# Fields of the odd tiles loaded by GpSimd, 80 rows at once and 48 rows in small blocks

## Chip, cores and metric

The kernel runs on one core of a Trainium2 chip. The metric is the device time of one execution in microseconds. The kernel before took 686.77 us (median of three runs, 686.49 to 686.85). One further execution was taken with the hardware profiler; it took 686.68 us, and its trace spans 684.6 us.

## What is computed

`r_x` holds 2,048 samples of 32 fields with 64 numbers each (float32). For each of the 496 pairs of fields (i, j), i < j, there is a 64 x 64 matrix. The first field of the pair goes through the matrix, and the result is multiplied element by element with the second:

```python
xi = x[:, IDX_I]                                  # (2048, 496, 64)
xj = x[:, IDX_J]
out = jnp.einsum('bpe,pfe->bpf', xi, W) * xj      # (2048, 496, 64)
```

The output is 2048 x 496 x 64 x 4 bytes = 260 MB, the fields are 16.8 MB and the matrices 8.1 MB.

## The kernel before

**Tiles.** The samples are cut into 16 tiles of 128 samples, one sample to a partition. A row is one sample: 32 x 64 numbers, 8,192 bytes. The loops run over 8 rounds of an even and an odd tile. `x_sb` has two buffers of fields, buffer 0 for even tiles and buffer 1 for odd ones. The matrices (`w_sb`) are loaded once, in nine transfers, and stay.

**Steps.** A tile is worked in 39 steps. In each, TensorE multiplies up to eight pairs of each of two fields into PSUM (line 218), and VectorE multiplies the result with the second field of each pair and writes it to `staging` (lines 262 and 264). There are three PSUM slots, so TensorE waits on `drained`, which VectorE raises once a step.

**The next tile's fields.** TensorE needs the first fields transposed. Behind the steps 21, 25, 29 and 33 of a tile (`FLIPS`) it transposes four blocks of the next tile each time (line 187), and ScalarE copies them from PSUM to `left` (line 160). Ahead of the first of these, TensorE waits at line 225 until the next tile's fields have landed (`x_in`). They are loaded by one transfer of 128 rows that ScalarE issues at line 173; it waits only (line 172) until VectorE has finished the tile that used this buffer before. VectorE waits for the same semaphore at the start of a tile (line 240).

**Stores.** `staging` is a ring of 407 pairs. A tile leaves in six transfers that SyncE issues (line 141), each when its last step is done; each has 128 rows, of 15,616 to 28,160 bytes. VectorE writes a place of the ring only when the store that used it before has landed (line 248, `PLACE_FREE`). At the end SyncE waits for all stores (line 147).

**Queues.** Stores and matrices go through SyncE's DMA queue (q1 in the profile), the fields of tiles 1 to 15 through ScalarE's (q10). GpSimd only builds the identity matrix at the start. Both queues are served by the same 16 DMA engines.

Of the kernel before, what the change touches and what calls it, by code (L numbers as in the profile page):

```python
# [8 lines left out]
P = 128  # L9
N = 32  # L10
E = 64
# [3 lines left out]
SLOTS = 3  # L15
ROUND = 2
BATCH = 4
BATCHES = M // BATCH


# [10 lines left out]
def w_start(m):  # L31

    return sum(aligned(k) + 1 for k in range(m))
# [22 lines left out]
NSTEP = len(STEPS)  # L56
# [23 lines left out]
def place(odd, i):  # L80

    c = STORE_OF[i // 2]
    return PLACE[odd][c] + first_pair(i) - first_pair(2 * STORES[c][0])


def fields_kernel(nc, x, w, out):
    TILES = x.shape[0] // P
    ROUNDS = TILES // ROUND
    assert TILES % ROUND == 0 and ROUNDS >= 2
    x_rows = x.rearrange("b n e -> b (n e)")  # L90
    out_rows = out.rearrange("b p f -> b (p f)")

    with ExitStack() as ctx:  # L93
        def sb(name, shape, dt=F32):
            return ctx.enter_context(nc.sbuf_tensor(name, shape, dt))

        def sem(name):
            return ctx.enter_context(nc.semaphore(name))
# [3 lines left out]
        x_sb = sb("x_sb", [P, ROUND, N * E])  # L102
# [5 lines left out]
        turned = [ctx.enter_context(nc.psum_tensor(f"turned{k}", [P, BANK * E], F32)) for k in range(2)]  # L108

        w_in = [sem(f"w_in{c}") for c in range(len(W_CHUNKS))]  # L110
        x_in = [sem(f"x_in{k}") for k in range(ROUND)]
        ones_set = sem("ones_set")
        ident_set = sem("ident_set")
        flipped = sem("flipped")
# [2 lines left out]
        drained = sem("drained")  # L117
# [4 lines left out]
        def each_tile(eng, tile, to=None):  # L122

            with eng.Fori(0, ROUNDS if to is None else to) as i:
                for k in range(ROUND):
                    tile(ROUND * i + k, i, k)
# [23 lines left out]
        def _(pool):  # L150
# [2 lines left out]
            nc.gpsimd.affine_select(out=ident[:], in_=ident[:], compare_op=ALU.is_equal, fill=0.0, base=0,  # L153
                                    pattern=[[-1, P]], channel_multiplier=1).then_inc(ident_set, 1)

        @block.scalar
        def _(act):
            def copy_left(t, odd, b):
                act.wait_ge(flipped, t * BATCHES + b + 1)
                nc.scalar.copy(left[odd][:, b * BATCH:(b + 1) * BATCH, :].rearrange("p m b -> p (m b)"),  # L160
                               turned[b % 2][:, :]).then_inc(left_set, 1)

            for b in range(BATCHES):
                copy_left(0, 0, b)

            def tile(t, turn, odd, last=False):
                if last:

                    act.sem_inc(x_in[1 - odd], 16)
                else:  # L170

                    act.wait_ge(drained, SLOTS + t * NSTEP)
                    nc.scalar.dma_start(x_sb[:, 1 - odd, :], x_rows[bass.ds((t + 1) * P, P), :]
                                        ).then_inc(x_in[1 - odd], 16)
                for b in range(BATCHES):
                    copy_left(t + 1, 1 - odd, b)

            each_tile(act, tile, ROUNDS - 1)
            for k in range(ROUND):
                tile(TILES - ROUND + k, ROUNDS - 1, k, k == ROUND - 1)  # L180

        @block.tensor
        def _(pe):
            def flip(odd, b):
                for c in range(BATCH):
                    m = b * BATCH + c
                    done = nc.tensor.transpose(turned[b % 2][:, c * P:(c + 1) * P],  # L187
                                               x_sb[:, odd, 2 * m * E:(2 * m + 2) * E], ident[:])
                done.then_inc(flipped, 1)

            pe.wait_ge(ident_set, 1)
            pe.wait_ge(x_in[0], 16)
            for b in range(BATCHES):
                if b >= 2:

                    pe.wait_ge(left_set, b - 1)
                flip(0, b)

            def tile(t, turn, odd):
                w_seen, batch_seen = -1, -1  # L200
                for k, pieces in enumerate(STEPS):
                    slot = k % SLOTS

                    pe.wait_ge(drained, t * NSTEP + k + 1)
                    last_m = pieces[-1][0]
                    if odd == 0 and W_CHUNK_OF[last_m] > w_seen:
                        w_seen = W_CHUNK_OF[last_m]
                        pe.wait_ge(w_in[w_seen], 16)
                    if last_m // BATCH > batch_seen:
                        batch_seen = last_m // BATCH  # L210
                        pe.wait_ge(left_set, t * BATCHES + batch_seen + 1)
                    at = 0
                    for m, a, n, own in pieces:
                        for half, size in ((0, n + own), (1, n)):
                            if size:
                                rows = slice(half * E, (half + 1) * E)
                                col = (w_start(m) + a) * E
                                done = nc.tensor.matmul(products[slot][:, half, at * E:(at + size) * E],  # L218
                                                        left[odd][rows, m, :], w_sb[rows, col:col + size * E],
                                                        start=True, stop=True)  # L220
                        at += n + own
                    done.then_inc(multiplied, 1)
                    if k in FLIPS:
                        if FLIPS[k] == 0:
                            pe.wait_ge(x_in[1 - odd], 16 * (turn + odd + 1))

                        pe.wait_ge(left_set, (t + 1) * BATCHES + FLIPS[k] - 1)
                        flip(1 - odd, FLIPS[k])

            each_tile(pe, tile)  # L230

        @block.vector
        def _(dve):

            dve.sem_inc(drained, SLOTS)
            for of, c in sorted(CREDITS):
                dve.sem_inc(stored[of][c], 16)

            def tile(t, turn, odd):
                dve.wait_ge(x_in[odd], 16 * (turn + 1))  # L240
                for k, pieces in enumerate(STEPS):
                    slot = k % SLOTS
                    for m, a, n, own in pieces:
                        if a == 0:
                            for back, c in PLACE_FREE[odd].get(m, ()):
                                of = (odd - back) % 2
                                tiles = turn + (odd - back) // 2 + 1
                                dve.wait_ge(stored[of][c], 16 * (tiles + ((of, c) in CREDITS)))
                    dve.wait_ge(multiplied, t * NSTEP + k + 1)  # L249
                    at = 0  # L250
                    for m, a, n, own in pieces:
                        top, bottom = place(odd, 2 * m) * E, place(odd, 2 * m + 1) * E
                        if n:

                            begin = top + (1 + a) * E
                            dst = staging[:, begin:begin + n * E]
                            dst = bass.AP(dst.tensor, dst.offset, [list(dst.ap[0]), [bottom + a * E - begin, 2],
                                                                   [1, n * E]])
                            j = 2 * m + 2 + a
                            right = x_sb[:, odd, j * E:(j + n) * E]  # L260
                            right = bass.AP(right.tensor, right.offset, [list(right.ap[0]), [0, 2], [1, n * E]])
                            done = nc.vector.tensor_tensor(dst, products[slot][:, :, at * E:(at + n) * E], right, ALU.mult)  # L262
                        if own:
                            done = nc.vector.tensor_tensor(staging[:, top:top + E],  # L264
                                                           products[slot][:, 0, (at + n) * E:(at + n + 1) * E],
                                                           x_sb[:, odd, (2 * m + 1) * E:(2 * m + 2) * E], ALU.mult)
                        at += n + own
                    done.then_inc(drained, 1)

            each_tile(dve, tile)  # L270


# [27 lines left out]
```

## Time and profile before

| | |
|---|---|
| median of 3 runs | 686.77 us |
| the profiled execution: its own time | 686.68 us |
| its span in the trace | 684.6 us |
| bytes moved by DMA | 285.29 MB, mean 417 GB/s |
| busy: TensorE, VectorE | 591.9 us, 591.7 us |
| busy: ScalarE, GpSimd | 41.1 us, 0.7 us |
| stores (SyncE), issue to landing | 18.4 to 20.6 us (medians of the six sizes) |
| fields (ScalarE), issue to landing | 13.1 us (median of 15) |

"DMA share" is the mean over the 16 DMA engines of the time that their packets took. A packet's record overlaps the next one's a little, so that a stretch in which all engines work can read 1.01. A view of one stretch that reads 0.06 is one engine of sixteen. The profile does not name the engine of a packet.

### The profile page before, as it was taken

To read this page: it belongs to the slowest core of one execution; us is meant where nothing else is said; L and a number is where in the kernel's file an instruction comes from. 1 tells how busy PE (TensorE), PEld (TensorE's weight loads), DVE (VectorE), ACT (ScalarE), POOL (GpSimd) and SP (SyncE) were. 2 spreads that over 40 slices of the span, in tenths; PEclk is the share of its full clock that TensorE was granted. 3 is DMA by queue.
4 is the path that set the end of the run, shared out by engine and by line. 5 is a ranking of instruction groups with operands and counts; after the bars stand their busy time and mean duration, and the time that the engine had idled before them with its cause. 6 is when DMAs were issued, how large, how long until landed. Compare 5 with 4: busy or idle time off the path is not lost.

```text
span 684.6 us, 8644 instructions
## 1 busy us (share of the span) xinstructions
PE 591.9 (86%) x2800; PEld 255.4 (37%) x2800; DVE 591.7 (86%) x880; ACT 41.1 (6%) x69; POOL 0.7 (0%) x6
## 2 busy tenths in 40 slices
PE   6988979889799897998889988888979989799970
PEld 3352423434243343433444333342433434344330
DVE  3989979889799798998879988998979989799980
ACT  2010100001000010100001000010100101000010
POOL 0000000000000000000000000000000000000000
PEclk9999999999999999999989999999999999999995
DMA  8999999999999999999999999999999999999994
GB/s 364 419 428 428 432 430 435 422 435 425 425 436 421 431 430 421 434 419 435 428 389 431 412 435 413 436 431 421 437 406 397 430 429 416 417 404 422 429 430 183
DMA packets 17429, 285.29 MB, mean 417 GB/s; under 512 B 1936, under 2 KB 1936, under 8 KB 2832
## 3 DMA queue, kind: packets, MB, share of 16 engines
q1 hardware_dynamic: 15264, 269.49, 92.8%
q10 hardware_dynamic: 2160, 15.73, 5.4%
q8 instruction: 3, 0.05, 0.0%
q14 instruction: 2, 0.02, 0.0%
HBM read 25.17 MB, written 260.05 MB: 417 GB/s over the span
## 4 chain that ended last, share of the span: by engine, by line
DMA 63%; DVE 13%; issue 11%; PE 9%; DVEq 0%; SPq 0%
DMA out<-staging 62%; DVE staging L262 11%; PE products L218 9%; DVE staging L264 2%; PE turned L187 1%; DMA x_sb<-x 1%; DVEq L249 0%; SPq L141 0%; DVEq L93 0%
## 5 line engine op out<-in xcount | busy, mean ns | idle before, releaser
L262 DVE TENSOR_TENSOR staging<-products,x_sb 128x768 f32<-128x768 f32 (+6 forms) x624 | 573.3, 967 | 73.5 <-DMA out<-staging 48.9
L218 PE MATMUL products<-w_sb,left 64*128 64x384 f32 (+5 forms) x2528 | 555.2, 549 | 66.0 <-DVE staging L262 54.8
L218 PEld LDWEIGHTS products<-w_sb,left 64*128 64x128 f32 x2528 | 225.6, 192 | 365.8 <-DVE staging L262 232.1
L160 ACT COPY left<-turned 128x512 f32<-128x512 f32 x68 | 39.8, 585 | 619.3 <-PE turned L187 619.3
L264 DVE TENSOR_TENSOR staging<-products,x_sb 128x64 f32<-128x64 f32 x256 | 52.8, 211 | 0.0
L187 PE MATMUL turned<-ident,x_sb 128*128 128x128 f32 x272 | 45.8, 295 | 5.9 <-DMA x_sb<-x 5.9
L187 PEld LDWEIGHTS turned<-ident,x_sb 128*128 128x128 f32 x272 | 29.9, 145 | 42.3 <-issue 42.0
L160 ACT ACT_TABLE_LOAD x1 | 1.3, 1283 | 0.8 <-PEq L293 0.8
L153 POOL TENSOR_SCALAR_AFFINE_SELECT ident<-ident 128x128 f32<-128x128 f32 x1 | 0.3, 292 | 0.1
L151 POOL MEMSET ident<- 128x128 f32 x1 | 0.2, 204 | 0.3 <-POOLq L293 0.3
L293 POOL MEMSET const-bfloat16-1.0<- 128x1 bf16 x1 | 0.1, 102 | 0.0
L293 POOL MEMSET const-uint8-127<- 128x1 uint8 x1 | 0.1, 102 | 0.0
L293 POOL MEMSET const-float32-0.0<- 128x1 f32 x1 | 0.1, 99 | 0.3 <-issue 0.3
L293 POOL MEMSET const-float32-1.0<- 128x1 f32 x1 | 0.1, 99 | 0.0
## 6 DMA issues: line engine op xcount, KB each, us to landing
out<-staging SPq DMA_DIRECT2D x16, 3520.0 KB, 18.7
out<-staging SPq DMA_DIRECT2D x16, 3008.0 KB, 18.4
out<-staging SPq DMA_DIRECT2D x16, 2784.0 KB, 20.6
out<-staging SPq DMA_DIRECT2D x16, 2496.0 KB, 19.6
out<-staging SPq DMA_DIRECT2D x16, 2112.0 KB, 20.4
out<-staging SPq DMA_DIRECT2D x16, 1952.0 KB, 20.4
x_sb<-x ACTq DMA_DIRECT2D x15, 1024.0 KB, 13.1
w_sb<-w SPq DMA_DIRECT2D x2, 1152.0 KB, 20.9
```

The costliest lines, as they stand in the source:

```text
L151: nc.gpsimd.memset(ident[:], 1.0).then_inc(ones_set, 1)
L153: nc.gpsimd.affine_select(out=ident[:], in_=ident[:], compare_op=ALU.is_equal, fill=0.0, base=0, pattern=[[-1, P]], channel_multiplier=1). ...
L160: nc.scalar.copy(left[odd][:, b * BATCH:(b + 1) * BATCH, :].rearrange("p m b -> p (m b)"), turned[b % 2][:, :]).then_inc(left_set, 1)
L187: done = nc.tensor.transpose(turned[b % 2][:, c * P:(c + 1) * P], x_sb[:, odd, 2 * m * E:(2 * m + 2) * E], ident[:])
L218: done = nc.tensor.matmul(products[slot][:, half, at * E:(at + size) * E], left[odd][rows, m, :], w_sb[rows, col:col + size * E], start=Tr ...
L262: done = nc.vector.tensor_tensor(dst, products[slot][:, :, at * E:(at + n) * E], right, ALU.mult)
L264: done = nc.vector.tensor_tensor(staging[:, top:top + E], products[slot][:, 0, (at + n) * E:(at + n + 1) * E], x_sb[:, odd, (2 * m + 1) * ...
L293: nc = bacc.Bacc("TRN2", target_bir_lowering=False, num_devices=1)
```

## The change

The fields of the even tiles are loaded as before. Those of the odd tiles are issued by GpSimd, in its own loop over the rounds, behind the same wait on `drained`. Instead of one transfer of 128 rows there are 13: one with the rows 0 to 79, and for each of the six blocks of eight rows from 80 to 127 one with the first 128 columns (512 bytes of each row) and then one with the other 1,920 columns (7,680 bytes). All 13 raise `x_in[1]` by 16, so those who wait for an odd tile's fields wait for 208 more instead of 16.

```diff
+BLOCKS = range(80, P, 8)
+FIRST = 128
...
+        X_DONE = [16, 16 * (1 + 2 * len(BLOCKS))]
...
+            with pool.Fori(0, ROUNDS) as i:
+
+                pool.wait_ge(drained, SLOTS + 2 * i * NSTEP)
+                nc.gpsimd.dma_start(x_sb[0:BLOCKS[0], 1, :], x_rows[bass.ds((2 * i + 1) * P, BLOCKS[0]), :]
+                                    ).then_inc(x_in[1], 16)
+                for r in BLOCKS:
+                    for a, b in ((0, FIRST), (FIRST, N * E)):
+                        nc.gpsimd.dma_start(x_sb[r:r + 8, 1, a:b], x_rows[bass.ds((2 * i + 1) * P + r, 8), a:b]
+                                            ).then_inc(x_in[1], 16)
...
-                else:
+                elif odd:
 
                     act.wait_ge(drained, SLOTS + t * NSTEP)
-                    nc.scalar.dma_start(x_sb[:, 1 - odd, :], x_rows[bass.ds((t + 1) * P, P), :]
-                                        ).then_inc(x_in[1 - odd], 16)
+                    nc.scalar.dma_start(x_sb[:, 0, :], x_rows[bass.ds((t + 1) * P, P), :]).then_inc(x_in[0], 16)
...
-                            pe.wait_ge(x_in[1 - odd], 16 * (turn + odd + 1))
+                            pe.wait_ge(x_in[1 - odd], X_DONE[1 - odd] * (turn + odd + 1))
...
-                dve.wait_ge(x_in[odd], 16 * (turn + 1))
+                dve.wait_ge(x_in[odd], X_DONE[odd] * (turn + 1))
```

## Rows read from the trace of the kernel before

**Rows 1.** The page, parts 2 and 3: DMA in 40 slices, totals, queues.

```profile
DMA  8999999999999999999999999999999999999994
DMA packets 17429, 285.29 MB, mean 417 GB/s; under 512 B 1936, under 2 KB 1936, under 8 KB 2832
q1 hardware_dynamic: 15264, 269.49, 92.8%
q10 hardware_dynamic: 2160, 15.73, 5.4%
```

**Rows 2.** The chain that ended last, by engine.

```profile
DMA 63%; DVE 13%; issue 11%; PE 9%; DVEq 0%; SPq 0%
```

**Rows 3.** Stages: stretch, length, busy PE, PEld, DVE, ACT, POOL, clock, DMA share, GB/s.

```profile
112.00:193.00 81.00, 71.89 (x342) 31.44 (x340) 71.81 (x109) 4.68 (x8) 0.00 (x0) 0.96 1.01 429
355.00:438.00 83.00, 74.83 (x360) 31.11 (x356) 75.80 (x114) 4.68 (x8) 0.00 (x0) 0.98 1.00 420
519.00:528.00 9.00, 8.73 (x40) 3.04 (x38) 9.00 (x13) 0.00 (x0) 0.00 (x0) 1.00 0.91 387
```

**Rows 4.** The same view of the end of the kernel.

```profile
664.60:674.70 10.10, 0.00 (x0) 0.00 (x0) 0.59 (x3) 0.00 (x0) 0.00 (x0) 0.63 1.00 426
674.90:683.60 8.70, 0.00 (x0) 0.00 (x0) 0.00 (x0) 0.00 (x0) 0.00 (x0) 0.50 0.06 26
```

**Rows 5.** DMA packets of the stretch from 674.8 to 683.7 us.

```profile
DMA packets 14, 0.22 MB, mean 25 GB/s; under 512 B 2, under 2 KB 2, under 8 KB 2
q1 hardware_dynamic: 14, 0.22, 5.9%
```

**Rows 6.** Who waited for whom over the whole kernel.

```profile
DVE staging L262 <- DMA out<-staging: 48.9, 29, 3.0
DVE staging L262 <- PE products L218: 24.3, 21, 11.6
SPq L147 <- DMA out<-staging: 18.1, 4, 6.5
```

**Rows 7.** DMA packets while an odd tile's fields are loaded, 424.6 to 432.6 us.

```profile
DMA packets 286, 3.30 MB, mean 412 GB/s; under 512 B 32, under 2 KB 32, under 8 KB 32
q1 hardware_dynamic: 143, 2.26, 70.3%
q10 hardware_dynamic: 143, 1.04, 30.8%
```

**Rows 8.** DMA issues: names, issuer, count, KB each, median us to landing.

```profile
out<-staging SPq DMA_DIRECT2D x16, 1952.0 KB, 20.4
x_sb<-x ACTq DMA_DIRECT2D x15, 1024.0 KB, 13.1
x_sb<-x SPq DMA_DIRECT2D x1, 1024.0 KB, 4.9
```

**Rows 9.** Line 173: the load of the next tile's fields.

```profile
L173 ACTq DMA_DIRECT2D x_sb<-x x15: 364/365/387, 9.9 to 585.8; - x15
DMA to landing us min/median/max: 8.3/13.1/14.4
```

**Rows 10.** Instructions in order of time, from 420 us: start, us, instruction.

```profile
420.30 0.36 ACTq L173 DMA_DIRECT2D x_sb<-x  x1
428.35 4.08 DVE L262 TENSOR_TENSOR staging<-products,x_sb 128x1024 f32<-128x1024 f32 x4 [2.67 <-DMA out<-staging]
444.35 0.66 PE L187 MATMUL turned<-ident,x_sb 128*128 128x128 f32 x4
```

**Rows 11.** Waits from 421 to 504 us, two tiles.

```profile
DVE staging L262 <- DMA out<-staging: 8.2, 5, 2.8
DVE staging L262 <- PE products L218: 1.6, 3, 0.9
```

## The prediction

> **What bounds the kernel now.** I read the chain of waits first: DMA has 63% of it [rows 2], with VectorE (13%) and TensorE (9%) far behind. The page's DMA lines [rows 1] show 9 in nearly every slice and 92.8% + 5.4% = 98.2% of sixteen engines' time; 49 us of VectorE's waiting is for places of `staging` whose store hasn't landed [rows 6]. So the DMA engines bound it, and the bytes stay what they are: 285.29 MB. What could change is only how they lie on the sixteen engines.
>
> The end shows that they don't lie well. Up to 674.7 us all engines work (share 1.00, 426 GB/s); from 674.9 to 683.6 us the share is 0.06 and the rate 26 GB/s [rows 4]. That is one engine of sixteen, alone, and it has only 14 packets left [rows 5], while SyncE waits [rows 6]. Each transfer gives each engine the same (one load of fields is 2,160 / 15 = 144 packets [rows 1]: 128 rows of one packet each and 16 completions, so 8 rows and one completion an engine). So one engine is slower than the others: for equal work it needs 9 us more at the end, and before that the others had to wait for it, since a place of the ring comes free when the last of the sixteen is done. This shows in the middle: early, from 112 to 193 us, the rate is 429 GB/s, but from 355 us on there are stretches such as 519 to 528 us with share 0.91 and 387 GB/s although VectorE is busy all through [rows 3].
>
> How much is in it: the mean load of an engine is 98.2% of 684.6 = 672.3 us as recorded. Full stretches read up to 1.01 [rows 3], so the true mean lies between 672.3 / 1.01 = 665.6 and 672.3. The slow engine works from about 1.8 us (the first load is issued at the start and lands 4.9 us later [rows 8]; a row takes 0.3 us, eight of them 2.5) to 683.7, some 682 us. The other fifteen then have (16 x 665.6 - 682) / 15 = 664.5 us, or 671.7 with the higher mean.
>
> **The change, part by part.**
>
> *The rows.* An engine takes whole rows. The 80 rows can go 5 to an engine. A transfer of 8 rows has work for at most eight engines. Two transfers are issued for each block, so if each takes the next eight, the short one always goes to one half and the long one always to the other. Per odd tile an engine of the light half has 5 + 6 x 128/2048 = 5.375 rows, one of the heavy half 5 + 6 x 1920/2048 = 10.625; before it was 8. That is 2.625 rows less or more. A row costs 0.31 us: q10's 30.8% of 16 x 8.0 us is 39.4 us for 127 rows [rows 7] (and 8,192 bytes at 26 GB/s [rows 4] are 0.315). So an engine of the light half loses 0.81 us per odd tile, one of the heavy half gains 0.81; over 8 odd tiles 6.5 us. No row shows how a transfer of 8 rows is laid out. If both transfers of a block went to the same eight, it would be 11 rows against 5, 0.93 us, 7.4 us over the kernel. In either case the question is on which side the slow engine is. With it in the light half: 682 - 6.5 = 675.5 us of work for it, and 664.5 + 6.5 = 671.0 to 671.7 + 6.5 = 678.2 for the heavy ones. The later of the two sets the end: span 684.6 - 6.5 = 678.1 us if it is still the slow engine, and 1.8 + 678.2 + 0.9 = 680.9 us if it is the heavy half at the upper bound. With it in the heavy half: span 684.6 + 6.5 = 691.1 us. I take the light half, at 679.0, a third of the way from 678.1 to 680.9, since the overlap of records is seen in most full stretches.
>
> The Trainium skill has a rule for the layout: *DMA: Bandwidth & Descriptors*, section "Why a DMA increments its semaphore by 16 and not by 1", says that the engines used are the largest number up to 16 that divides the row counts, and that GpSimd's transfers which need fewer take consecutive engines from a cursor that goes round; all sixteen raise the semaphore in any case. By it the layout is the alternating one above, and with a cursor that begins at engine 0 the long parts go to engines 8 to 15. The same page ("Latency and other measured facts") says that engines 7 and 15 are usually slower, one in each half; by the first the result is about -6.5 us, by the second +6.5. This trace shows one slow engine, not which.
>
> *More packets.* Per odd tile each engine gets 12 more completions and 3 more data packets (11 instead of 8): 15 packets, 120 over 8 tiles. The recorded load of an engine is at most 672.3 - 17.83 MB / 26.8 GB/s (429 / 16 [rows 3]) = 7 us above its bytes, over 1,089 packets: 6.4 ns a packet, so 0 to 0.8 us. A short data packet may cost more than its bytes; I take 0.5 us for all. The side below nothing is excluded: the bytes don't shrink.
>
> *Writes to few partitions.* A load of 128 rows is spread over all partitions; eight engines that write eight neighbouring partitions may get in each other's way. Nothing in the trace shows such a load. Below: nothing. Above: the first load of all, with cold queues, took 4.9 us against 2.5 us of bytes [rows 8], a factor of 2; on the heavy half 6 x 0.29 us doubled is 1.7 us per odd tile, 14 us in all. The store packet between two load packets (below) leaves the writes idle two thirds of the time, so I take 0.1 us per odd tile, 0.8 us, on the heavy half alone, where the margin to the slow engine hides about half: 0.3 us.
>
> *When the fields arrive.* The wait is the same `drained` count, so GpSimd can issue when ScalarE did: 420.3 us in the tile shown [rows 10]. Before, landing took 13.1 us [rows 9] and the first transposition was at 444.35 us [rows 10], so 24 us may pass. The two queues take turns packet by packet: 143 of each in the same 8 us [rows 7]. With GpSimd's queue in q10's place an engine has 5 + 6 + 13 = 24 packets to get through, each behind one store packet. A pair takes 8 us / (143 / 16) = 0.90 us, the store packet 0.90 - 0.31 = 0.59 of it; 24 x 0.59 + 3.3 (the heavy half's data) = 17.5 us, and 1 to 4 us to start: landing about 18.5 to 21.5 us behind the issue. That is just inside 24. The 28,160-byte rows that come later take 1.0 us each; if five of the turns fall on them it is 2 us more. How long GpSimd needs for a transfer no row shows: below, ScalarE's 0.37 us [rows 9], 13 times 4.7 us, hidden behind the turns; above, each in series with the fastest landing, 13 x 4.9 = 64 us, which would be longer than a tile. I take below 1.5 us each, which the turns hide. An overrun of some us costs nothing: VectorE has 8.2 + 1.6 us of slack in two tiles [rows 11], and a store lands 20 us behind its issue [rows 8], so the queue has more than 10 us of work in front of it when TensorE stalls. ScalarE loses 8 issues of 0.37 us, worth nothing; nothing is queued behind the waiting GpSimd.
>
> **The sum.** Span 679.0 + 0.5 + 0.3 = 679.8 us. Around the span lie 686.68 - 684.6 = 2.1 us, and the runs' median is 0.1 us above the profiled one: 682.0 us, 0.7% less. Own range of this case: 679.5 to 685.
>
> **Rivals.**
>
> *The slow engine gets the long parts.* It already ends last and has no slack, so each odd tile adds 0.81 us to it: +6.5, with the packets +0.5: span 691.6, time 693.8 us. For: nothing in the trace says which half is which. Against: the same. It decides with one fact, the side; any surplus on that engine goes straight into the end.
>
> *The rows are spread evenly after all*, by halves that alternate from tile to tile or by cutting rows into parts for all sixteen: then nothing moves and the packets cost 0 to 0.8 us: 686.8 to 687.6 us. Against: one packet per row [rows 1].
>
> *The slow engine is slower with GpSimd's queue in use.* Its handicap is 682 - 664.5 = 17 us over 16 tiles, 1.1 us a tile of 41. If it doubled while GpSimd's packets are under way (20 us of 82), it would be +0.5 us per odd tile, +4 us: 686 us; a smaller growth gives 683.5 to 686. The same section of the Trainium skill as above offers, as its best guess for the slow engines, contention of GpSimd's descriptor rings; here there is a slow engine with no GpSimd transfer at all, which speaks against that cause, but not against a further loss by it.
>
> *The fields come late.* Landing 35 us behind the issue instead of 21 stalls TensorE 11 us in each odd tile's predecessor; less the slack of 8 to 10 us that is 1 to 3 us a pair, or 8 to 24 us: 690 to 706 us. For: 13 transfers and no row for GpSimd's pace. Decides above some 2.5 us per transfer.
>
> **How the numbers follow.** Forecast 0.55; slow engine in the heavy half 0.22; partly eaten gain 0.10; evenly spread 0.08; fields late 0.05. No row decides the side; that I put the light one ahead, 65 to 22, is a judgement and not a reading. What a measurement can tell from no change is about 0.2%, 1.4 us. Faster by more: 0.55 + 0.10 = 0.65; within: 0.09; slower: 0.26. The range has to reach across to the heavy case: 679.5 to 694.2.
>
> **What would show it.** Right: the end stretch with share 0.06 shrinks from 8.7 us to 3 us or less; the stretches with 0.91 go; VectorE's waits for stores fall below 49 us; a load's landing takes about 20 us; TensorE doesn't wait at line 187. Wrong: a single-engine tail that grows (the heavy half), the same tail (evenly spread), waits for `x_sb` at line 187 and a landing above 24 us (late), or an end with eight engines busy (share 0.5) and a time near 684 us (heavy half overloaded).

## The result and the profile after

The changed kernel took 708.49 us (median of four runs, 705.95 to 709.18) against 686.80 us before: 1.031 times as long (95% interval 1.0284 to 1.0336). The forecast was 682.0 us, with a range from 679.5 to 694.2. The profiled execution took 708.57 us, its span is 706.6 us, 22.0 us more than before.

The page after: its DMA parts, and then the chain that ended last (columns as in [rows 1, 2]):

```profile
DMA packets 20117, 285.30 MB, mean 404 GB/s; under 512 B 4240, under 2 KB 4624, under 8 KB 5904
...
q1 hardware_dynamic: 15264, 269.49, 91.2%
q0 software_dynamic: 3840, 8.40, 3.3%
q10 hardware_dynamic: 1008, 7.34, 2.5%
```

```profile
issue 32%; DMA 31%; DVE 25%; PE 8%; POOL 1%; POOLq 1%; DVEq 0%; SPq 0%
DMA x_sb<-x 22%; DVE staging L278 21%; DMA out<-staging 6%; PE products L234 6%; DVE staging L280 4%; DMA w_sb<-w 3%; PE turned L203 2%; POOL x_sb L170 1%; POOLq L170 1%; DVEq L265 0%; SPq L140 0%; POOLq L166 0%; DVEq L131 0%; DVEq L98 0%; 
```

The bytes are the same, but the chain no longer goes through the stores (62% of the span before by the page, 6% now). It goes through the loads of `x_sb`. GpSimd's queue has 3,840 packets: 480 per odd tile, 30 per engine. Data are 80 + 48 + 48 = 176 of them, and 13 x 16 = 208 are completions. That leaves 96. It is what 12 transfers of eight rows give if the eight engines that have no data in one post two small packets each instead of one. The profile doesn't name the engine of a packet, so this is worked out from the counts.

Waits after (who waited for whom, us in total, times, longest), the lines that answer to [rows 6]:

```profile
DVE staging L278 <- PE products L234: 91.2, 30, 12.9
...
PE turned L203 <- DMA x_sb<-x: 69.6, 8, 10.4
DVE staging L278 <- DMA out<-staging: 13.0, 6, 3.1
PE products L234 <- DMA w_sb<-w: 4.9, 3, 2.0
```

TensorE waits 69.6 us for fields (6.0 of them are the very first load, as before), VectorE therefore 91.2 us for TensorE instead of 24.3, and hardly any more for stores. One such wait in order of time (start us, us, instruction), which answers to [rows 10]:

```profile
269.29 0.53 POOL L166 DMA_DIRECT2D x_sb<-x  x1 [78.66 <-DVE staging L280]
269.88 6.98 POOL L170 DMA_DIRECT2D x_sb<-x  x12
...
299.24 1.11 PE L203 MATMUL turned<-ident,x_sb 128*128 128x128 f32 x4 [9.59 <-DMA x_sb<-x]
```

Thirty microseconds pass between the issue and the transposition, 9.59 of them waiting. GpSimd itself was done with its 13 issues after 7.6 us: it is not the pace. The packets of 278 to 284 us show what is:

```profile
DMA packets 301, 2.50 MB, mean 417 GB/s; under 512 B 119, under 2 KB 135, under 8 KB 148
...
q1 hardware_dynamic: 151, 2.25, 88.1%
q0 software_dynamic: 150, 0.26, 11.2%
```

The two queues take turns one for one, 150 to 151, as in [rows 7], but now most of GpSimd's turns carry next to nothing: its 150 packets hold 0.26 MB, where ScalarE's 143 held 1.04 MB. Stages of that tile and of the start (columns of [rows 3]):

```profile
0.00:10.00 10.00, 3.73 (x16) 3.01 (x16) 0.00 (x0) 3.26 (x5) 7.41 (x19) 1.00 0.80 268
10.00:20.00 10.00, 7.05 (x32) 3.01 (x32) 6.83 (x8) 0.36 (x1) 0.00 (x0) 1.00 1.03 237
20.00:30.00 10.00, 7.09 (x36) 3.45 (x38) 8.75 (x12) 0.00 (x0) 0.00 (x0) 1.00 1.01 313
...
290.00:300.00 10.00, 0.76 (x4) 0.72 (x4) 1.57 (x3) 0.00 (x0) 0.00 (x0) 0.67 1.04 443
300.00:310.00 10.00, 10.00 (x48) 5.47 (x48) 7.44 (x11) 1.76 (x3) 0.00 (x0) 0.82 0.68 291
```

From 290 to 300 us TensorE and VectorE stand nearly still while the store queue works on what it has; from 300 to 310 us it has run dry for a part of the time (share 0.68). And the start is slow: 237 and 313 GB/s, with the DMA share still at 1.0. Here are the lines of the kernel before for the same two stretches:

```profile
10.00:20.00 10.00, 9.89 (x40) 3.28 (x38) 8.35 (x9) 0.21 (x1) 0.00 (x0) 1.00 1.02 426
20.00:30.00 10.00, 9.64 (x42) 3.15 (x40) 10.00 (x15) 0.00 (x0) 0.00 (x0) 1.00 1.02 408
```

One line looks like a success. At the end of the changed kernel the single-engine stretch of 8.7 us [rows 4] is gone; the last two microseconds are

```profile
704.60:706.40 1.80, 0.00 (x0) 0.00 (x0) 0.00 (x0) 0.00 (x0) 0.00 (x0) 0.50 0.33 141
```

That was the sign I had named for "the slow engine is relieved". It proves nothing: the tail can also go because the store queue runs dry in every round, which gives the slow engine time to catch up. The runs below in which fields are not late (e1, e4, e6) have the tail back.

### The profile page after: what moved, and what is told of

It is laid out like the page before. It is cut to its first block, busy times and chain, and to the rows that moved or that the text cites. A ratio compares the mean times of both kernels' runs of the same rounds, so it can differ in the third digit from the quotient of the medians.

```text
span 706.6 us, 8962 instructions
## 1 busy us (share of the span) xinstructions
PE 592.3 (84%) x2800; PEld 254.6 (36%) x2800; DVE 590.4 (84%) x880; ACT 41.1 (6%) x69; POOL 53.3 (8%) x110
## 3 DMA queue, kind: packets, MB, share of 16 engines
q1 hardware_dynamic: 15264, 269.49, 91.2%
q0 software_dynamic: 3840, 8.40, 3.3%
## 4 chain that ended last, share of the span: by engine, by line
issue 32%; DMA 31%; DVE 25%; PE 8%; POOL 1%; POOLq 1%; DVEq 0%; SPq 0%
DMA x_sb<-x 22%; DVE staging L278 21%; DMA out<-staging 6%; PE products L234 6%; DVE staging L280 4%; DMA w_sb<-w 3%; PE turned L203 2%; POOL x_sb L170 1%; POOLq L170 1%; DVEq L265 0%; SPq L140 0%; POOLq L166 0%; DVEq L131 0%; DVEq L98 0%; POOL x_sb L166 0%
## 5 line engine op out<-in xcount | busy, mean ns | idle before, releaser
L278 DVE TENSOR_TENSOR staging<-products,x_sb 128x768 f32<-128x768 f32 (+6 forms) x624 | 575.4, 973 | 104.9 <-PE products L234 91.2
L234 PEld LDWEIGHTS products<-w_sb,left 64*128 64x128 f32 x2528 | 222.3, 191 | 331.5 <-DVE staging L278 192.1
L203 PE MATMUL turned<-ident,x_sb 128*128 128x128 f32 x272 | 49.4, 312 | 69.6 <-DMA x_sb<-x 69.6
L203 PEld LDWEIGHTS turned<-ident,x_sb 128*128 128x128 f32 x272 | 32.2, 154 | 107.5 <-issue 107.2
L280 DVE TENSOR_TENSOR staging<-products,x_sb 128x64 f32<-128x64 f32 x256 | 54.8, 220 | 0.0
L170 POOL DMA_DIRECT2D x_sb<-x x96 | 48.2, 502 | 8.0
L166 POOL DMA_DIRECT2D x_sb<-x x8 | 4.4, 547 | 556.0 <-DVE staging L280 555.4
```

The source lines that it names most:

```text
L166: nc.gpsimd.dma_start(x_sb[0:BLOCKS[0], 1, :], x_rows[bass.ds((2 * i + 1) * P, BLOCKS[0]), :]).then_inc(x_in[1], 16)
L170: nc.gpsimd.dma_start(x_sb[r:r + 8, 1, a:b], x_rows[bass.ds((2 * i + 1) * P + r, 8), a:b]).then_inc(x_in[1], 16)
L280: done = nc.vector.tensor_tensor(staging[:, top:top + E], products[slot][:, 0, (at + n) * E:(at + n + 1) * E], x_sb[:, odd, (2 * m + 1) * ...
```

## Experiments

Three suspects stood after the two traces: the layout of the eight-row transfers (and where the slow engine is in it), the number of turns, and the start. Behind each time stand its ratio to the kernel before, taken beside it on the same chip, and the 95% interval of the ratio. The runs came to three chips, on which the kernel before took 686.60 to 686.81 us. Cut lines of an edit are marked by three dots; the counts for which the others wait follow the number of transfers.

**Fewer transfers, same rows (e1).**

```diff
...
-                    for a, b in ((0, FIRST), (FIRST, N * E)):
+                    for a, b in ((0, N * E),):
```

> GpSimd loads the odd tiles with 7 transfers instead of 13: 80 rows, then six blocks of 8 whole rows. Same bytes as in the changed kernel. Theory (turns): the fields come late because each engine has 30 packets in GpSimd's queue per odd tile (3,840 / 8 / 16), completions of engines without data included, and each waits for one store packet. With 7 transfers it should be 18 or fewer; landing some 18 to 20 us behind the issue instead of 30, TensorE's wait for x_sb (63.6 us in the seven later tiles) gone, two tiles in about 81.5 us instead of 85.3. The slow start (first store lands 7 us later) stays. Time about 688 us (684 to 691). Rival (GpSimd's pace, or writes to few partitions): the wait for x_sb stays at 5 us or more per odd tile, time above 698 us.

Measured: 703.82 us (ratio 1.0245; 1.0228 to 1.0262). Neither theory was right alone. As expected GpSimd's queue has 18 packets per engine and odd tile (2,304 / 8 / 16), and the waits for `x_sb` are gone but for the first load of all. The queue's line and the waits:

```profile
q0 software_dynamic: 2304, 8.39, 3.1%
```

```profile
DVE staging L278 <- DMA out<-staging: 52.8, 29, 3.3
DVE staging L278 <- PE products L234: 37.5, 34, 12.7
PE turned L203 <- DMA x_sb<-x: 6.0, 1, 6.0
```

But the time fell by only 4.7 us; the stores are the bound again, and at a slower pace than before. And the one-engine tail is back, 694.3 to 701.5 us:

```profile
694.30:701.50 7.20, 0.00 (x0) 0.00 (x0) 0.00 (x0) 0.00 (x0) 0.00 (x0) 0.50 0.06 25
```

**GpSimd's queue alone (e2).** One transfer of 128 rows, `x_sb[0:P, 1, :]`, no blocks.

> GpSimd loads the odd tiles, but in one transfer of 128 rows, behind the same wait as in the changed kernel. No unequal load of the engines, 9 packets per engine. Theory (turns): no late fields, one engine ends alone by about 9 us as in the kernel before; two tiles in 82.7 us. The start tells two reasons apart: if the first odd load merely collides with the matrices because it is issued at 2 us instead of 10 us, the first store still lands near 40 us and the time is about 694 us; if the small blocks are what slows the start, it lands near 33 us and the time is 687 us. Rival (GpSimd's queue itself is slow): time above 698 us with waits for x_sb.

Measured: 686.77 us (1.0; 0.9991 to 1.001). So with one transfer of 128 rows neither GpSimd, nor its queue, nor the early issue at 2 us costs anything; from 10 to 20 us the rate is 424 GB/s. All of the loss comes with the small transfers.

**The first load later (e3).**

```diff
+            pool.wait_ge(left_set, BATCHES)
             with pool.Fori(0, ROUNDS) as i:
```

> The changed kernel with one wait more: GpSimd begins its loop only when ScalarE has copied the first tile's four blocks, so the first odd load is issued near 10 us as in the kernel before instead of 2 us. Theory (early issue): the first store lands at about 33 us instead of 40, everything behind it is unchanged, time 701 us (700 to 703). Rival (the small blocks slow the matrices whenever they come): first store near 40 us, time 707 to 709 us.

Measured: 705.02 us (1.0267; 1.0249 to 1.0284), between the two. The slow stretch wasn't avoided, it moved: 354 GB/s from 10 to 20 us, and then

```profile
20.00:30.00 10.00, 9.63 (x44) 3.30 (x44) 10.00 (x14) 0.00 (x0) 0.00 (x0) 1.00 1.06 236
```

At both moments that were tried, the small blocks slow the matrices beside which they come. The 3.5 us that were gained go with shorter waits for `x_sb` (24.7 us instead of 69.6); why the waits are shorter with the same 30 packets was not tested apart.

**ScalarE instead of GpSimd (e4).** ScalarE issues 80 rows and six blocks of eight whole rows for the odd tiles.

```diff
...
+                    rows = P if odd else BLOCKS[0]
+                    nc.scalar.dma_start(x_sb[0:rows, 1 - odd, :], x_rows[bass.ds((t + 1) * P, rows), :]
+                                        ).then_inc(x_in[1 - odd], 16)
+                    if rows < P:
+                        for r in BLOCKS:
+                            nc.scalar.dma_start(x_sb[r:r + 8, 1 - odd, :], x_rows[bass.ds((t + 1) * P + r, 8), :]
+                                                ).then_inc(x_in[1 - odd], 16)
...
```

> ScalarE issues everything, as before the change, but the odd tiles' fields as 80 rows and six blocks of 8 whole rows. It asks whether the gain can be had without GpSimd's queue, whose engines without data post two small packets for each transfer. If the eight engines that get the blocks don't include the slow one, the single-engine tail of 8.7 us nearly goes and the time is about 680 us (678 to 683); if they include it, the tail grows to 15 us or more and the time is 692 to 695 us. The fields should land in time: 18 packets on the loaded engines, 6 on the others. Rival (writes to few partitions): waits for x_sb, no gain on either side.

Measured: 702.7 us (1.0235; 1.0217 to 1.0252), within 1.2 us of e1: the issuer hardly matters here either, and the matrices have their slow stretch too (214 GB/s from 20 to 30 us). The start is in this time, so neither of the two times expected could come out, and the side had to wait for a run without it. The tail didn't decide it either: it is neither gone nor 15 us long, but 6.8 us (692.6 to 699.4 us).

**The start taken out (e5, e6).** Both load the first odd tile in one transfer of 128 rows and the other seven in parts, e5 in the 13 of the change, e6 in 7 with whole rows.

```diff
-            with pool.Fori(0, ROUNDS) as i:
+            pool.wait_ge(drained, SLOTS)
+            nc.gpsimd.dma_start(x_sb[:, 1, :], x_rows[P:2 * P, :]).then_inc(x_in[1], 16)
+            with pool.Fori(1, ROUNDS) as i:
...
```

> The changed kernel, except that the first odd tile is loaded by one transfer of 128 rows; the other seven by 13 transfers. Theory (the 8-row transfers slow the matrices: in the changed kernel 237 GB/s from 10 to 20 us against 426 before): the start is as in the kernel before, 7 us are gone, time about 699 to 702 us. With 30 packets per engine the waits for x_sb at the transposition stay (3 to 9 us per odd tile). Rival (the loss at the start has another cause, such as GpSimd's issue at 2 us): the first store still lands near 40 us, time above 704 us.

> As the run before, but the blocks are not split in columns: 7 transfers, 18 packets per engine. No waits for x_sb. What is left is the unequal load: the eight engines that get the blocks carry 11 rows instead of 8, the slow one among them, 3 x 0.31 = 0.93 us per odd tile, seven times 6.5 us. Theory (load of the slow engine alone): 686.8 + 6.5 = 693.3 us. Rival (8-row transfers also cost by themselves in the steady state, as the 10.5 us behind the start of the run with whole-row blocks suggest, 1.5 us per odd tile): 696 to 698 us.

Measured: 701.06 us (1.0205; 1.0188 to 1.0222) and 695.01 us (1.0122; 1.0105 to 1.0139). The start is whole again in e5, at 426 and 408 GB/s, the same as before the change, and the time is 7.4 us below the changed kernel. Between e5 and e6, which differ in the column split alone, lie 6.0 us and the waits. Of e5:

```profile
DVE staging L280 <- PE products L236: 90.7, 27, 11.7
PE turned L205 <- DMA x_sb<-x: 72.6, 8, 10.3
DVE staging L280 <- DMA out<-staging: 8.0, 5, 2.4
```

Of e6:

```profile
DVE staging L280 <- DMA out<-staging: 52.5, 29, 3.1
DVE staging L280 <- PE products L236: 30.0, 29, 11.1
PE turned L205 <- DMA x_sb<-x: 5.8, 1, 5.8
```

e6 has no late fields and no slow start left, and is 8.4 us slower than the kernel before on the same chip (686.60). If each transfer took the next eight engines, six blocks would give every engine three rows and the rows alone would cost nothing. My 6.5 us for a slow engine with three rows more fell short by 1.9, and the time alone can't tell unequal rows from a price of the blocks themselves. The DMA queues can. Their shares times the span are the mean work of an engine: 97.4% of 693.6 = 675.6 us in e6, 98.2% of 684.9 = 672.6 us in e2. So the average engine has 3.0 us more work and 5.7 us more idle time, as when fifteen wait for one.

The tail, however, is not longer than the 8.7 us of the kernel before, although the slow engine has more to do:

```profile
686.60:693.00 6.40, 0.00 (x0) 0.00 (x0) 0.00 (x0) 0.00 (x0) 0.00 (x0) 0.50 0.06 25
```

Its length says that one engine ends last, and not by how much that engine is overloaded.

**Rows that are not neighbours (e7).** As e1, with every fourth or second row, in `x_sb` and in the source alike.

```diff
+                for r, step in ((80, 4), (81, 4), (82, 4), (83, 4), (112, 2), (113, 2)):
...
+                    nc.gpsimd.dma_start(x_sb[r:r + 7 * step + 1:step, 1, :], rows).then_inc(x_in[1], 16)
```

> As the run with whole-row blocks (7 transfers from GpSimd, all eight odd tiles), but each block of eight takes every fourth (twice) or every second row instead of eight neighbours: rows 80, 84, ... 108 and so on. Bytes, packets and engines are the same. Theory (eight engines writing eight neighbouring partitions get in each other's way): the start gets back most of its 7 us (matrices at over 400 GB/s from 10 to 20 us) and the time falls from 703.8 to about 695 to 698 us. Rival (it is not where the rows lie but that a transfer uses eight engines): the start stays slow, time 702 to 705 us.

Measured: 699.16 us (1.0184; 1.0167 to 1.0201), 4.7 us less than e1: between the two times expected. Of e7, and behind it of e1:

```profile
10.00:20.00 10.00, 7.05 (x32) 3.01 (x32) 7.27 (x8) 0.02 (x1) 0.00 (x0) 1.00 1.00 279
20.00:30.00 10.00, 9.49 (x44) 3.82 (x44) 10.00 (x15) 0.00 (x0) 0.00 (x0) 1.00 1.02 421
```

```profile
10.00:20.00 10.00, 6.65 (x18) 2.81 (x20) 4.59 (x5) 0.33 (x1) 0.00 (x0) 0.91 1.04 193
20.00:30.00 10.00, 9.91 (x40) 4.68 (x36) 7.99 (x9) 0.00 (x0) 0.00 (x0) 0.75 1.00 351
```

Rows that lie near each other are a part of the slow start (193 to 279 and 351 to 421 GB/s), not all of it. The edit spreads the rows at both ends of the transfer, so it doesn't tell the source from `x_sb`. The Trainium skill (*SBUF — State Buffer*, "Door 1: The DMA port swizzle") says that four neighbouring partitions share one of sixteen ports: by it the rows 80 to 87 lie on two ports and the same number at a stride of four on eight. These traces agree in direction; what the rest of the slow start is stays open.

**A ladder of block sizes (e8, e9, e11, e12).** All from ScalarE, first odd load plain, the other seven with blocks of n rows behind a larger transfer:

```diff
+BLOCKS = [(96, 7), (103, 7), (110, 7), (117, 7), (124, 4)]     # e8, behind 96 rows
+BLOCKS = [(112, 4), (116, 4), (120, 4), (124, 4)]              # e9, behind 112 rows
+BLOCKS = [(112, 8), (120, 8)]                                  # e11, behind 112 rows
+BLOCKS = [(112, 6), (118, 6), (124, 4)]                        # e12, behind 112 rows
```

> ScalarE loads the odd tiles from the second on as 96 rows, four blocks of seven rows and one of four; the first in one transfer. A transfer of seven rows uses seven engines. If the slow engine is the last of the eight that a block of eight rows uses, it now gets 6 rows instead of 8 per odd tile, 0.62 us less, and the time falls below the kernel before: 682 to 685 us. If it is one of the first seven it gets 10 or 11 rows and the time is 692 to 697 us. The seven engines have 10 rows, 0.62 us more in a pair of tiles, less than the 1 us per tile by which they are ahead. Rival (neighbouring rows cost by themselves): above 690 us although the single-engine tail shrinks.

> ScalarE loads the odd tiles from the second on as 112 rows and four blocks of four. A block of four uses four engines. In the run with blocks of seven the slow engine had 10 rows, one of each of the four blocks of seven and none of the block of four, if the packets between its late store packets are read rightly; so it should be none of the four that a block of four uses. Theory: the slow engine has 7 rows instead of 8, 7 x 0.31 = 2.2 us less over the kernel; the four others have 11, 0.93 us more per odd tile, of which they have 2 us to spare. Time 684.6 us (684 to 685.5). Rival 1 (it is one of the four): 11 rows, 686.8 + 6.5 = 693 us. Rival 2 (a block costs the slow engine something by itself, whoever carries it, as the 1.8 us that the whole-row blocks cost beyond their rows suggest): 686.5 to 688 us.

> ScalarE loads the odd tiles from the second on as 112 rows and two blocks of eight: the slow engine, one of the eight, has 9 rows instead of 8. Theory (load of the slow engine): a third of the whole-row case, 7 x 0.31 = 2.2 us, time 689.0 us. Rival (a fixed price per transfer or per odd tile): 687 or above 690 us.

> ScalarE loads the odd tiles from the second on as 112 rows, two blocks of six and one of four. If the slow engine is the seventh of those that a block of seven uses, it has 7 rows: 684.6 us, as with blocks of four but with less load on the others (9 or 10 rows). If it is the fifth or sixth it has 9 rows: 689 us.

Measured: e8 692.14 us (1.0079; 1.0063 to 1.0096), e9 684.91 us (0.9973; 0.9962 to 0.9985), e11 689.71 us (1.0046; 1.0033 to 1.006), e12 689.08 us (1.0035; 1.0021 to 1.0049).

| run | rows of the slow engine per odd tile, if it carries blocks of 8, 7 and 6 but not of 4 | 7 x (rows - 8) x 0.31 us | measured | mean work of an engine |
|---|---|---|---|---|
| e6 | 5 + 6 = 11 | +6.5 | +8.4 | 675.6 |
| e8 | 6 + 4 = 10 | +4.3 | +5.5 | 672.8 |
| e11 | 7 + 2 = 9 | +2.2 | +2.9 | 673.2 |
| e12 | 7 + 2 = 9 | +2.2 | +2.3 | 673.4 |
| e2 | 8 | 0 | 0.0 | 672.6 |
| e9 | 7 + 0 = 7 | -2.2 | -1.9 | 672.7 |

One assumption orders all six: small transfers go to a nested set of engines, always the same, and the slow one is in it from blocks of six on (blocks of five were not run). e9 and e11 were expected by it at 684.6 and 689.0 us; e12, with 684.6 or 689, decided that it is the fifth or sixth. The rival, a price of each block by itself, doesn't fit: e9 has four blocks and is the fastest, e11 has two and is slower than the kernel before. And from e8 to e12 the mean work of an engine stays within about 1 us of e2's while the time moves by 7.2 us (these shares are rounded, which makes some 0.7 us). So the engines wait more, and don't work more. Only e6, whose blocks GpSimd issues, has 3 us more work as well. Blocks of four are the only kind here that spares the slow engine; e9 is faster than the kernel before by just under 0.3%, and its interval ends below 1.

**Both parities (e10).** The split of e9 for even and odd tiles from the third on.

> The same split for the fields of all tiles from the third on, even and odd. The slow engine has 2 rows less in two tiles, the four carriers 6 more (1.86 us), just below the 2.0 us by which they are ahead in two tiles plus the 0.6 us. Theory: 683 us at best, 685 if the carriers take over as the last; the single-engine tail falls to a few us. Rival 1 (slow engine among the four): 699 us. Rival 2 (blocks cost by themselves): above 687 us.

Measured: 685.12 us (0.9976; 0.9965 to 0.9988), no more than e9. The end shows why:

```profile
675.40:680.80 5.40, 0.00 (x0) 0.00 (x0) 0.00 (x0) 0.00 (x0) 0.00 (x0) 0.50 0.31 132
```

A share of 0.31 is five engines of sixteen (and 132 GB/s are five times the 26 of one). That fits the slow one and the four carriers ending late together; were the slow one a carrier itself, it would be four (0.25).

## Why the prediction was wrong

Three steps failed: the term for the rows has the wrong sign (-6.5 us forecast, up to 8.4 measured), the start was put at nothing (7.4 us), and late fields were said to be free (6.0 us).

**What the bound is: right.** Equal shares, one engine slower, the others waiting for it. The row price held roughly: in the ladder a row on the slow engine costs 0.27 (e9: 1.9 / 7) to 0.41 us (e11: 2.9 / 7), against 0.31. For e6 the 3 us of added work can hold the excess of 1.9; in e8 and e11 its cause is open.

**The layout and the side: wrong.** I took the alternating layout, with the slow engine in the light half, for -6.5 us. The runs show the same-eight layout, which the text priced at 7.4 us either way, with the slow engine among the eight; for seven tiles that is 6.5 us, and e6 measures +8.4. So the term has the other sign. For ScalarE's blocks the ladder shows the layout; for GpSimd's it is worked out from e6, and from e1 and e4, which agree within 1.2 us. The text said that no row decides the side; the 0.55 was a guess. The Trainium skill (*DMA: Bandwidth & Descriptors*, "Why a DMA increments its semaphore by 16 and not by 1") has GpSimd's short transfers move on through the engines by a cursor; by that rule e6 would load all engines alike, and e6 disagrees with 8.4 us, where more work spread evenly would make 3.0 (675.6 against 672.6 us). The same section of the Trainium skill knows an exception for some of GpSimd's direct copies, which give each engine in turn a sixteenth of the rows, rounded up; by it every block of eight rows lies on the same eight engines, and e6 agrees with that. The same page of the Trainium skill puts ScalarE's short transfers on the lowest-numbered engines and ("Latency and other measured facts") names engines 7 and 15 as usually the slow ones; by both together e8 and e12 would have spared the slow one, and both disagree (+5.5 and +2.3 us).

**The start: not priced at all.** The first odd load runs beside the matrices, and I treated all eight loads alike. Under "writes to few partitions" I set 0.8 us for the whole kernel with an upper bound of 14. With the first odd load whole, 7.4 us are gone (708.49 - 701.06); some 2 us of them can be this tile's share of the turns and the rows, which cost (6.0 + 8.4) / 7 us a tile in the seven others. What differs there is that the neighbours in the queue are loads that write to SBUF too, and not stores that read from it; that this is the reason is argued and not shown, and e7 shows only that the distance of the rows has a part in it. e2 shows that it isn't the early issue: one transfer of 128 rows at the same moment costs nothing.

**More packets and late fields: wrong in the count and in the price.** The text counted 24 turns; there are 30 (3,840 packets / 8 tiles / 16 engines). It gave 18.5 to 21.5 us from issue to landing; the transposition came after 30. And "24 us may pass" was itself too wide: those 24 us contained VectorE's waits for stores, and without them TensorE is ready 20.4 us behind the issue (30.0 less the 9.6 of waiting). So an overrun was not free, as the text had it ("costs nothing"): 8.2 us of its slack were waits for stores, which nearly go when the stores are no longer the bound (13.0 us in the whole changed kernel, 48.9 before). The split in columns costs 6.0 us (e5 against e6).

**The sum.** 7.4 (start) + 6.0 (turns) + 8.4 (rows on the slow engine and their blocks) = 21.8 us; measured 708.49 - 686.80 = 21.7. This agreement is no evidence: the three terms are the steps from the changed kernel over e5 and e6 to the kernel before, so they add up whatever the causes are. They also depend on the order of the steps. In e5 VectorE waits only 8.0 us for stores and the tail is gone, so there the late fields set the pace; with equal rows and late fields, which no run has, they could cost more than 6.0. The rival "the slow engine gets the long parts" (693.8) had the right mechanism for the third term, "the fields come late" (690 to 706) for the second; they were priced as alternatives, and the kernel had both, with a third.

**What would show it: two signs were bad ones.** The vanished tail stood for success; it vanishes in the changed kernel and in e5, whose queue runs dry, and in both the time is longer. A growing tail stood for the heavy half; in e4 and e6, with the slow engine in it, the tail is 6.8 and 6.4 us, against 8.7 before.

## What to carry to other kernels

A transfer of few rows need not spread: here ScalarE's land on the same few engines each time, and GpSimd's seem to. So before using such transfers for balance, find out with one run of each block size whether those are the engines to be loaded. By the counts, each of GpSimd's transfers costs turns in every engine's queue, also where it has no data, and a turn beside a store queue waits for one of that queue's packets. Terms that are measured by taking parts out one after the other add up to the whole by construction, and that is no check on them. Price the first iteration by itself: what runs beside it is not what runs beside the others.

## What the hardware showed that was not expected

- GpSimd's transfer of eight rows leaves 32 packets (8 with data and 24 small ones: 3,840 / 8 = 480 = 80 + 16 for the 80 rows + 12 x 32). ScalarE's leaves 16: e4 has 2,544 packets in q10, of which (2,544 - 7 x 144) / 8 = 192 = 96 + 6 x 16 per odd tile. The plainest reading, which no view shows engine by engine, is that GpSimd's short transfers take turns on all sixteen engines, and ScalarE's only on those that carry data.
- Small blocks beside other loads bring the whole core from 408 to 426 GB/s down to between 193 and 279 over ten microseconds, with the DMA share still at 1.0: the engines are busy, but each packet takes longer. From 10 to 20 us a packet of SyncE's queue, which loads the matrices, takes 0.44 us in the changed kernel (86.5% of 160 us for 317 packets of 6.3 KB on average) and 0.22 us in e2 (95.9% for 699 of 5.7 KB). Beside stores the same blocks show no such loss: in the 20 us behind each of its seven later issues the changed kernel moves 419 to 428 GB/s.
- The slow engine is the fifth or sixth of those that short transfers use, if these are a nested set: it carries blocks of eight, seven and six, and not of four (+2.9, +5.5, +2.3 and -1.9 us).
